# A graph network layer with a gated expert layer: the node norm's small operations go from VectorE to GpSimd in the sorting stage

**Trace summary.** One profiled execution on the slowest core, in us unless ns is written; L12 is line 12 of the kernel. 1 busy time (PEld: TensorE's weight loads), 2 busy tenths in 40 slices (PEclk: granted clock), 3 DMA queues, 4 the chain that ended last, 5 costly groups with the idle time before them and its releaser, 6 DMA issues. The chain is left out here.

```text
span 3199.7 us, 70228 instructions
## 1 busy us (share of the span) xinstructions
PE 2829.6 (88%) x20200; PEld 2375.4 (74%) x20201; DVE 2436.9 (76%) x5978; ACT 1639.5 (51%) x3211; POOL 791.5 (25%) x733
## 2 busy tenths in 40 slices
PE   4676769999999969999999999879989998499998
PEld 2333359998989968888888887557667776399998
DVE  8888889888888858888888887666666666666665
ACT  3665148777777722222222225756666666633332
POOL 1000017777787710000000000211121112122222
PEclk9887789999999989999999999989999999699999
DMA  2332039999999979999899991003344343566664
GB/s 45 117 105 82 7 99 370 355 354 354 354 355 353 352 301 328 335 332 339 332 335 336 344 339 50 0 20 123 135 152 158 135 149 144 215 199 216 209 214 142
DMA packets 214807, 710.53 MB, mean 222 GB/s; under 512 B 28495, under 2 KB 104313, under 8 KB 189514
## 3 DMA queue, kind: packets, MB, share of 16 engines
q1 hardware_dynamic: 130778, 405.55, 37.1%
q0 software_dynamic: 83952, 304.02, 24.6%
HBM read 383.91 MB, written 340.05 MB: 226 GB/s over the span
## 5 line engine op out<-in xcount | busy, mean ns | idle before, releaser
L1409 PE MATMUL coll_ps_sum<-coll_rows,coll_hot 128*128 128x256 f32 x2940 | 657.4, 381 | 29.0 <-DVE coll_hot L1344 28.9
L1409 PEld LDWEIGHTS coll_ps_sum<-coll_rows,coll_hot 128*128 128x128 f32 x2940 | 550.9, 191 | 105.9 <-DVE coll_hot L1344 31.3
L915 POOL DMA_INDIRECT messages<-send_msg,send_to x448 | 525.3, 1173 | 165.5 <-issue 139.9
L1060 PE MATMUL send_ps_msg<-send_parts,send_pick 128*128 128x256 f32 x3584 | 538.9, 293 | 1.1
L1100 ACT ACTIVATE send_msg<-send_ps_msg 128x1024 f32<-128x1024 f32 x448 | 459.2, 1025 | 140.5 <-PE send_ps_msg L1060 138.9
L1060 PEld LDWEIGHTS send_ps_msg<-send_parts,send_pick 128*128 128x128 f32 x3584 | 456.2, 190 | 12.4 <-issue 4.8
L1344 DVE TENSOR_SCALAR coll_hot<-coll_nodes,coll_rows 128x128 f32<-128x128 f32 x1470 | 393.3, 340 | 4.1 <-issue 1.8
L963 DVE TENSOR_SCALAR send_pick<-send_ps_local,edges_down 128x512 fp32r<-128x512 f32 x448 | 334.1, 746 | 8.4 <-PE send_ps_local L1048 1.5
L1463 ACT ACTIVATE nodes_hid<-coll_ps_turned 128x256 f32 (+1 forms) x98 | 37.6, 383 | 552.2 <-PE coll_ps_turned L1241 552.2
L2006 DVE TENSOR_TENSOR gate_act_lo<-gate_act_h,gate_act_hi 128x512 fp32r<-128x512 f32 x200 | 140.1, 701 | 172.8 <-ACT gate_act_hi L1915 162.2
L1538 POOL CAST lin_x_hi<-lin_hT 128x1024 fp32r<-128x1024 f32 x25 | 28.9, 1158 | 941.2 <-ACT lin_hT L1674 888.0
(11 more groups left out here) (324 smaller groups left out, 5819.0 us busy)
## 6 DMA issues: line engine op xcount, KB each, us to landing
coll_rows<-messages SPq DMA_DIRECT2D x98, 1300.0 KB, 7.3
coll_rows<-messages SPq DMA_DIRECT2D x98, 1170.0 KB, 7.3
exp_pay<-regions SPq DMA_DIRECT2D x105, 646.0 KB, 4.2
send_window<-node_rows SPq DMA_DIRECT2D x112, 128.0 KB
node_rows<-sort_xn SPq DMA_DIRECT2D x25, 512.0 KB, 5.0
coll_own<-node_rows SPq DMA_DIRECT2D x98, 128.0 KB, 4.2
sort_xt<-in_x_dram SPq DMA_DIRECT2D x24, 512.0 KB, 4.3
layers_w<-in_x_dram SPq DMA_DIRECT2D x24, 384.0 KB
```

The source lines that it names most:

```text
L915: pool.indirect_dma_start(out=runs_out[:, :], out_offset=bass.IndirectOffsetOnAxis(ap=to[:, s, q:q + 1], axis=0), in_=msg[:, s, q, :, :].r ...
L1060: ins = pe.matmul(ps_msg[:, q % 2, a, :], pick[:, q * RUN + a, :], parts[:, s % 2, part, :], start=(part == 0), stop=(part == 1))
L1409: ins = pe.matmul(ps_sum[:, s, 0:D], hot_of(s, j), features(u, j), start=(j == CX), stop=(j == CJ - 1))
```

**Starting point.**

- median of 3 runs: 3207.02 us (3205.88 to 3208.4)
- the profiled execution: 3201.47 us
- its span in the trace: 3199.7 us
- VectorE busy: 2436.9 us (76%), 5978 instructions
- TensorE busy: 2829.6 us (88%), 20200 instructions
- ScalarE busy: 1639.5 us (51%), 3211 instructions
- GpSimd busy: 791.5 us (25%), 733 instructions

**Reference program.**

```python
def _layernorm(x, axis=-1, eps=1e-05):
    m = jnp.mean(x, axis=axis, keepdims=True)
    v = jnp.var(x, axis=axis, keepdims=True)
    return (x - m) / jnp.sqrt(v + eps)
...
msgs = edge_vals[:, None] * x[edge_col]
agg = jax.ops.segment_sum(msgs, edge_row, num_segments=n)
h = (1.0 + eps[0]) * x + agg
h = _bn_relu(h @ W1 + b1, g1, be1)
h = _bn_relu(h @ W2 + b2, g2, be2)
...
x = x + _L0_gnn_ref(_layernorm(x, axis=-1), src, dst, edge_weight, ...)
x = x + _L0_ffn_ref(_layernorm(x, axis=-1)[None], ...)[0]
```

**Patch.** The three tiny operations and the clearing of the last slot leave VectorE's order and become a loop of their own on GpSimd, which follows ScalarE from the first chunk on. GpSimd forms the reciprocal in another way: a power of -1 as a first guess and one Newton step, each of these waited for through a new semaphore, `pool_steps`. VectorE's order is otherwise the same.

```diff
@@ Constants
+        self.pool_steps = m.sem("pool_steps")
@@ sort_edges
+        less = m.sb("less", [P, CH, 1])
+        guess = m.sb("guess", [P, CH, 1])
+        miss = m.sb("miss", [P, CH, 1])
@@ block.gpsimd, after the constants
+                pool.memset(less[:], -1.0).then_inc(iotas, 1)
+                pool.wait_ge(iotas, 10)
+                steps = Steps(pool, c.pool_steps)
+
+                def means(i, s):
+
+                    pool.wait_ge(total_ready, i + 1)
+                    if later(i, 2):
+                        pool.wait_ge(norm_ready, i - 1)
+                        pool.sem_inc(pool_turn, 1)
+                    pool.tensor_scalar(mean[:, s], total_x[:, s], -1.0 / D, None, ALU.mult).then_inc(mean_ready, 1)
+
+                def scales(i, s):
+
+                    pool.wait_ge(std_ready, i + 1)
+                    if later(i, 2):
+                        pool.wait_ge(xn_ready, i - 1)
+                        pool.sem_inc(pool_turn, 1)
+                    steps.restart()
+                    steps.link(pool.tensor_tensor(guess[:], std[:, s], less[:], ALU.pow))
+                    steps.link(pool.tensor_tensor(miss[:], std[:, s], guess[:], ALU.mult))
+                    steps.link(pool.tensor_scalar(miss[:], miss[:], -1.0, 2.0, ALU.mult, ALU.add))
+                    steps.link(pool.tensor_tensor(rstd[:, s], guess[:], miss[:], ALU.mult))
+                    pool.tensor_tensor(lift[:, s], mean[:, s], rstd[:, s], ALU.mult).then_inc(norm_ready, 1)
...
+                norm(0, 0)
+                norm(1, 1)
+                with pool.Fori(1, LAST // 2, 1) as i:
+                    norm(2 * i, 0)
+                    norm(2 * i + 1, 1)
+                pool.wait_ge(xn_ready, LAST - 1)
+                pool.memset(xt[:, 0], 0.0).then_inc(slot_set, 1)
+                norm(LAST, 0)
@@ block.vector
-                def means(i, s):
-
-                    steps.restart()
-                    if i == LAST:
-                        dve.wait_ge(xn_ready, LAST - 1)
-                        dve.memset(xt[:, 0], 0.0).then_inc(slot_set, 1)
-                    dve.wait_ge(total_ready, i + 1)
-                    dve.tensor_scalar(mean[:, s], total_x[:, s], -1.0 / D, None, ALU.mult).then_inc(mean_ready, 1)
-
-                def scales(i, s):
-
-                    dve.wait_ge(std_ready, i + 1)
-                    if i >= 2:
-                        dve.wait_ge(xn_ready, i - 1)
-                    steps.link(dve.reciprocal(rstd[:, s], std[:, s]))
-                    dve.tensor_tensor(lift[:, s], mean[:, s], rstd[:, s], ALU.mult).then_inc(norm_ready, 1)
-
@@ buckets
-                    i, phase = divmod(n - BATCH, 3)
-                    if 0 <= i < NCH and phase == 0:
-                        means(i, i % 2)
-                    if 0 <= i < NCH and phase == 2:
-                        scales(i, i % 2)
```

More of the change, by code:

```diff
@@ L336, in sort_edges @@
         dve_turn = c.dve_turn
+        pool_turn = c.pool_turn
         COLS = 1 + VALS
@@ L412, in _, with norm @@
                 pool.iota(spread, [[1, BATCH], [0, P]], base=0, channel_multiplier=-1).then_inc(iotas, 1)
+                pool.memset(less[:], -1.0).then_inc(iotas, 1)
[18 more added lines that the diff above has]
+                    pool.tensor_tensor(lift[:, s], mean[:, s], rstd[:, s], ALU.mult).then_inc(norm_ready, 1)
+                def norm(i, s):
+                    means(i, s)
+                    scales(i, s)
+                norm(0, 0)
[6 more added lines that the diff above has]
+                norm(LAST, 0)
             @block.scalar
```

**Forecast.** VectorE was taken to bound the sorting stage. 50.5 - 4 - 1 - 4 = 41.5 us off gives 3165.5 us at the median; forecast 3152 to 3175 us, chance 0.69; range 3152 to 3182, about 0.85.

**After the run.** Faster: a run takes 1.5% less time than it did.

| | before | after |
|---|---|---|
| median | 3207.71 us (4 runs, 3205.88 to 3209.09) | 3160.77 us (4 runs, 3156.65 to 3163.07) |
| profiled execution, its span | 3201.47, 3199.7 us | 3158.67, 3156.9 us |
| sorting stage, from the start of the first comparison to the start of VectorE's last but one operation in it (L720, the runs' node numbers) | 38.3 to 444.0: 405.7 us | 39.1 to 397.4: 358.3 us |

The ratio is 0.9851, 95% interval 0.9839 to 0.9863: 47 us faster, where 41.5 were forecast and the full removed time was 50.5. A second measurement of the changed kernel gave 3160.65 us, 0.9861 (0.9843 to 0.9878), and a stage of 356.7 us.

The account below looks back on a forecast made before the run.

Parts of the forecast that it names:

- The bound and what goes: Sorting stage: VectorE sets the pace, held up by the norm inside its own order; a chunk's norm costs 1.83 us.
- 50.5 us removed: VectorE's sorting-stage time removed: 38.4 us idle, 11.0 us of operations over 25 chunks, and clearing the last chunk's slot.
- 4 us off at the start: Start of the sorting loop: about 10.1 us removed, but TensorE's low clock limits the gain to 6, 4 less.
- 1 us off at the sums: After the second and third batch sums, removal lengthens VectorE's wait for TensorE: 1 us taken, bound 0 to 5.
- GpSimd on VectorE's path, 4 us: Shared SBUF access in the sorting stage: GpSimd's operations hold up VectorE; 4 us taken, 31 if all work is held.
- lower case: Only VectorE's comparisons are held by GpSimd: 2 us in all, plus 3 us or none in the first 28.
- GpSimd's own time, 1.25 us a chunk: Six small norm operations a chunk: five at 0.15 us, the power at 0.5 us; 0.8 to 6.3 by the ends.
- ScalarE's path charged with nothing: Norm through ScalarE and GpSimd ends near 271 us, ScalarE's next work is at 339: cover 68 us, nothing charged.
- (a): Rival: TensorE falls to the low clock now and then in the steady loop; 15 us less gain, 3180; chance 0.12.
- (b): Rival: GpSimd holds more than comparisons, or the power takes 1 to 2 us; 3180 to 3195 us; chance 0.12.
- (c): Rival, slower: a long power holds the shared access; 3 us eats the gain, 4 gives about 3230; chance 0.04.
- (d): Rival, nothing gained within 0.2%: power near 3 us, or norm over 11.7 us a chunk delays ScalarE; chance 0.03.

**Why the prediction was right.**

- **The bound and what goes.** VectorE's order set the stage, and it lost time to a partner it waited for. Right, and shown by two kernels that kept all operations on VectorE and moved only their place (23 and 27 us), and by one that removed two of three operations, kept the wait and lost 5.5 us of stage.
- **50.5 us removed.** The stage fell by 47.4 and 49.0 us in two profiles.
- **4 us off at the start.** Measured 10.1 - 6.8 = 3.3, and 2.5 in the second profile.
- **1 us off at the sums.** VectorE's waits in front of the reductions rose from 10.8 to 15.2 us, 3.27 of that at the start, which leaves 1.1.
- **GpSimd on VectorE's path, 4 us.** This is the term that was wrong: it is 0 to 0.3 us. The lower case of my estimate gave a comparison half of GpSimd's remaining time as a wait. The loop shows comparisons that start in a power and lose nothing, and the start shows GpSimd shut out instead of squeezing in. With 0 in its place the sum is 45.5 us, 3161.5: the measured 3160.8 to 1 us. The stage fell by 2 to 3.5 us more than this sum; the smaller loss at the start is 0.7 to 1.5 of them, the rest I have not split. Two of my signs of being right failed to come: the comparisons are not longer, and the first squares on ScalarE are at 61.5 us and not near 43. One of my signs of being wrong came and meant nothing: a power of over 1 us.
- **GpSimd's own time, 1.25 us a chunk.** Too low by half: about 2.4 us without the two stuck operations, from a power of 1.04 and plain ones of 0.2 to 0.4 on average.
- **ScalarE's path charged with nothing.** Right in effect, with less room than stated. I had the norm done near 271 us with 68 us of cover; it was done near 304 with 29.6 left. A chunk took 9.4 and not 9 us, and the first two lost 18 and 6 us; a third sign, the norm done by 290 us, failed by this. That the cover held is partly luck: it was less than half of what I had. One more operation of a microsecond would have shown in the time, as the chain with two powers did.
- **The rivals.** (a) TensorE's clock stayed at 1.00 in the steady loop, where its idle time had gone; the low clock remained at the sums over a batch. I had read the 0.87 of the earlier trace rows as a quarter of the loop's time at the low level; without the third sum, which that stretch takes in, it is 0.93 to 0.94, about an eighth, so this rival had less for it than I gave it. (b) holds for operations with many elements, and costs little: 72 copies of 784 elements cost 3 to 5 us. The power took over 1 us and cost none of the 15 to 30. (c) named the wrong mechanism for the slow side: a power of 1 us, and three more of them, cost VectorE nothing. What does turn the sign is the length of ScalarE's chain, which I had only in (d), from 11.7 us a chunk on. It begins earlier: with 11.2 on average the stage was 10 us longer, with 13.3 it was 68.

The Trainium skill (SBUF — State Buffer, Who interferes with whom) calls the pair of ports that VectorE and GpSimd share an exclusive lock, and says, of VectorE's two-port modes, that the first of the two gets the pair for its whole instruction and the other blocks fully. For the copies the trace agrees (1.28 us for 0.87). For the power it does not: comparisons that start inside its 1.04 us are not held. The Trainium skill also says that reductions never contend on this chip, and here they keep their 747 to 978 ns (976 before) beside all of GpSimd's work.

**What to carry to other kernels.**

When an engine that sets the pace waits on a semaphore in the middle of a hand-written order, first move the wait to where its condition is already met: one group earlier gave half of what the move to another engine gave. Move such a chain as a whole or not at all, since one wait left behind kept the price here. And reckon the moved chain against the deadline of whoever needs its end: it ran slower here than its operations alone, and what was added to it cost more than its own time (1.7 us a chunk for 1.12).

**What the runs showed that I had not expected.**

- GpSimd can be shut out for as long as comparisons with two SBUF inputs follow each other on VectorE without a gap: the first mean, a 128x4 operation, took 17.8 us in seven of the nine profiles that have it on GpSimd, a power took 14.3 us in the eighth, and one operation at the seven comparisons after the first sum took 4.3 to 6.9 us in all nine. In the ninth, with a memset after each seventh comparison, none of those among the first 28 took over 1.71 us. It is not a rule: other small operations got in among the comparisons and took 0.4 to 0.7 us.
- An operation of GpSimd with four elements a partition never delayed a comparison visibly, even at 1.04 us; copies of 784 elements did, by up to 0.41 us, and its memset of 1024 elements delayed a small operation of VectorE by 0.77.
- A chain across three engines can fall in step with the loop it runs beside: 9.4, 11.7 and 14.1 us, four, five and six groups of 2.347 us, are the commonest chunks of chains that differ by 1.12 and 3.36 us. A third to a half of the chunks are of this length; that the comparisons hold them to it is argued and not shown.
- Without VectorE's idle time TensorE's mean clock in the loop between the sums was 1.00 and not 0.93 to 0.94, and matmuls with weights of 128x64, half of the usual 128x128, into an unused corner raised it at the sums too (from 0.72 to 0.87 around the last one).
